# Inverse stage of a spectral convolution: output stores issued by ScalarE instead of SyncE

**Trace summary.** The page is one execution under the profiler, slowest core; times in us unless marked ns, Lnnn a source line. Parts: engine busy times, 40 slices in busy tenths (PEclk is TensorE's granted clock), DMA queues, the critical chain, the costliest instruction groups (busy, mean ns, idle before and its releaser), DMA issues.

```text
span 2894.2 us, 90920 instructions
## 1 busy us (share of the span) xinstructions
PE 2329.6 (80%) x39936; PEld 2225.8 (77%) x39936; DVE 1600.4 (55%) x2310; ACT 1107.1 (38%) x1169; POOL 306.6 (11%) x1241
## 2 busy tenths in 40 slices
PE   7999999999999934545554454456999999999999
PEld 7999999999999934444444444456998888988988
DVE  5555555555555423534444444445776766766767
ACT  2444444444444424343334333332332323322323
POOL 2323323232332200000000000000000000000000
PEclk9999999999999966656576666657999999999999
DMA  7666777666677698989999998989999999999998
GB/s 196 194 201 191 210 223 209 194 193 191 194 225 218 169 218 282 319 284 318 298 289 292 322 290 287 306 270 342 358 367 378 370 369 375 385 361 365 372 374 310
DMA packets 385278, 818.14 MB, mean 283 GB/s; under 512 B 9744, under 2 KB 140816, under 8 KB 370576
## 3 DMA queue, kind: packets, MB, share of 16 engines
q1 hardware_dynamic: 318608, 741.81, 76.4%
q10 hardware_dynamic: 66272, 70.29, 8.9%
HBM read 541.53 MB, written 270.53 MB: 281 GB/s over the span
## 4 chain that ended last, share of the span: by engine, by line
PE 76%; issue 11%; DMA 9%; ACT 1%; SPq 1%; ACTq 1%; DVE 1%; POOL 0%; DVEq 0%; POOLq 0%
PE ps L961 17%; PE ps L869 16%; PE ps L882 16%; PE ps L973 13%; PE ps L936 12%; DMA wring<-L_conv_weights_imag_dram 7%; PE ps L896 1%; PE ps L898 1%; DMA f_spectrum<-arena 1%; ACTq L770 1%; DMA g_spectrum<-arena 1%; ACT arena L802 1%; PE ps L897 1%; DMA arena<-f_spectrum 0%; DMA wring<-in_x_dram 0%
## 5 line engine op out<-in xcount | busy, mean ns | idle before, releaser
L936 PE MATMUL ps<-arena,wring 128*32 128x64 f32 x16640 | 448.8, 296 | 476.4 <-issue 364.9
L936 PEld LDWEIGHTS ps<-arena,wring 128*32 128x32 f32 x16640 | 417.5, 168 | 507.6 <-issue 499.4
L961 PE MATMUL ps<-tab,arena 128*64 128x128 f32 x8192 | 515.3, 280 | 47.0 <-issue 33.7
L869 PE MATMUL ps<-tab,wring 128*128 128x128 f32 x4096 | 538.9, 277 | 13.8 <-ACT arena L735 11.8
L746 ACT ACTIVATE arena<-ps,stat 128x390 f32<-128x390 f32 (+1 forms) x384 | 342.6, 893 | 490.4 <-PE ps L882 490.4
L848 ACT ACTIVATE arena<-ps,small 128x1024 f16<-128x1024 f32 x256 | 285.2, 1114 | 629.7 <-PE ps L961 629.7
L882 PE MATMUL ps<-tab,arena 128*128 128x130 f32 x4096 | 522.1, 275 | 0.2 <-DVE arena L575 0.2
L961 PEld LDWEIGHTS ps<-tab,arena 128*64 128x64 f32 x8192 | 453.1, 139 | 74.0 <-issue 48.3
L869 PEld LDWEIGHTS ps<-tab,wring 128*128 128x128 f32 x4096 | 496.2, 193 | 14.1 <-issue 14.1
L690 DVE SCALAR_TENSOR_TENSOR arena<-ps,small,arena 128x1024 f16<-128x1024 f32 x256 | 328.6, 1284 | 293.1 <-ACT arena L848 293.1
L882 PEld LDWEIGHTS ps<-tab,arena 128*128 128x128 f32 x4096 | 489.7, 191 | 0.5 <-ACT arena L735 0.4
(11 more groups left out here) (34 smaller groups left out, 464.5 us busy)
## 6 DMA issues: line engine op xcount, KB each, us to landing
wring<-in_x_dram SPq DMA_DIRECT2D x128, 1024.0 KB, 14.6
out_dram<-wring SPq DMA_DIRECT2D x63, 2048.0 KB, 17.1
wring<-L_conv_weights_real_dram SPq DMA_DIRECT2D x32, 2080.0 KB, 18.2
wring<-L_conv_weights_imag_dram ACTq DMA_DIRECT2D x32, 2080.0 KB, 22.1
g_spectrum<-arena SPq DMA_DIRECT2D x32, 2080.0 KB, 22.3
arena<-g_spectrum SPq DMA_DIRECT2D x128, 520.0 KB, 11.5
f_spectrum<-arena SPq DMA_DIRECT2D x30, 2080.0 KB, 13.5
arena<-f_spectrum SPq DMA_DIRECT2D x15, 4160.0 KB, 27.2
```

The costliest lines, as they stand in the source:

```text
L869: ins = nc.tensor.matmul(ps_t[n][:, c * P:c * P + P], x1[j % XR][:, 4 * n + c], dft_h, start=True, stop=True)
L936: ins = nc.tensor.matmul(ps_g[(m * GPQ + n) % 4][OH * k:OH * k + OH, y - n * GK], w_sb[:, m % 2, :, k * KY + y], planes[:, s::2 - s, k, :, ...
L961: ins = nc.tensor.matmul(ps_v[n % 2][KH * r:KH * r + KH, b, :, o], g3[:, s, o, n * CB + b, r:r + KH], table.rearrange("p (h m) -> p h m", ...
```

**Timings so far.**

| what | value |
|---|---|
| time, median of 3 runs | 2899.74 us (2896.87 to 2903.57) |
| profiled execution: time, span | 2896.14 us, 2894.2 us |
| TensorE (PE) busy over the span | 2329.6 us (80%) |
| VectorE (DVE) busy over the span | 1600.4 us (55%) |
| ScalarE (ACT) busy over the span | 1107.1 us (38%) |
| queue q1 (SyncE): bytes, share of 16 DMA engines' span | 741.81 MB, 76.4% |
| queue q10 (ScalarE): bytes, share | 70.29 MB, 8.9% |
| store of a slot, issue to landing, median | 17.1 us |

**Reference program.**

```python
def _L0_conv_ref(x, weights_real, weights_imag, bias):
    x_freq = jnp.fft.rfft2(x, norm='ortho')              # x: (32, 64, 128, 128) float32
    x_seg = x_freq[:, :, :n_heads * mpx, :].reshape(Bn, C, n_heads, mpx, freq_W)
    w = weights_real.astype(jnp.complex64) + 1j * weights_imag.astype(jnp.complex64)
    out_top = jnp.einsum('bihxy,hioxy->bohxy', x_seg, w)  # 4 heads, 64 -> 64 channels, 16 x 65
    out_top = out_top.reshape(Bn, cout, n_heads * mpx, freq_W)
    out_freq = jnp.pad(out_top, ((0, 0), (0, 0), (0, freq_H - n_heads * mpx), (0, 0)))
    x_out = jnp.fft.irfft2(out_freq, s=(Hn, Wn), norm='ortho')
    return x_out + bias
...
x = x + _L0_conv_ref(_gn(x), L0_conv_weights_real, L0_conv_weights_imag, L0_conv_bias)
```

**Patch.** The stores of the inverse stage go from SyncE's program to ScalarE's. ScalarE issues the store of slot j of a quad after the activation of the second unit behind that slot's last one (the store of the last slot after the second activation of the next quad), waiting first for the sum `o_added`. SyncE keeps the loads: for each slot it waits for the store's semaphore and loads the next quad's input. The order of computation on TensorE and VectorE is not touched.

```diff
-            def store_out(i, j):
-                sp.wait_ge(o_added, i * BODY3 + (j + 1) * UC3)
-                sp.dma_start(rows(out, i, j, 0, UB), x3[:, j]).then_inc(stored[j], 16)
...
-            def out_quad(t, s, more=True):
+            def next_quad(t, s, more=True):

                 i = t * 2 + s
                 for j in range(XS3):
-                    store_out(i, j)
-                    if j > 0:
-                        sp.wait_ge(stored[j - 1], (i + 1) * 16)
-                        load_x3(i + 1, j - 1)
                     if j == XS3 - 1 and more:
                         sp.wait_ge(v_done, (i + 1) * BODY3)
                         load_g3(t + 1, s)
-                sp.wait_ge(stored[XS3 - 1], (i + 1) * 16)
-                load_x3(i + 1, XS3 - 1)
+                    sp.wait_ge(stored[j], (i + 1) * 16)
+                    load_x3(i + 1, j)
...
-            act.wait_ge(scale_step, 5)
-            for n in range(BODY3):
-                high_v(0, n)
-            with act.Fori(1, ITER3) as i:
+            def store_out(i, j):
+
+                act.wait_ge(o_added, i * BODY3 + (j + 1) * UC3)
+                act.dma_start(rows(out, i, j, 0, UB), x3[:, j]).then_inc(stored[j], 16)
+
+            def split_quad(i, first=False):
                 for n in range(BODY3):
                     high_v(i, n)
+                    j = (n - 1) // UC3 - 1
+                    if n % UC3 == 1 and j >= 0:
+                        store_out(i, j)
+                    elif n % UC3 == 1 and not first:
+                        store_out(i - 1, XS3 - 1)
+
+            act.wait_ge(scale_step, 5)
+            split_quad(0, first=True)
+            with act.Fori(1, ITER3) as i:
+                split_quad(i)
+            for n in range(UC3):
+                act.wait_ge(o_added, ITER3 * BODY3 - UC3 + n + 1)
+                act.dma_start(rows(out, ITER3 - 1, XS3 - 1, n * CB, n * CB + CB),
+                              x3[:, XS3 - 1, n * CB:n * CB + CB]).then_inc(stored[XS3 - 1], 16)
```

More of the change, by code:

```diff
@@ L250, in steps_of, with rows @@
                 step(NH - 1, j)
+        def rows(t, i, j, lo, hi):
+            quad = t[j * UB + lo:j * UB + hi, bass.ds(i * OQ, OQ)]
+            return quad.rearrange("b c (g h) w -> (c g) b (h w)", h=H0)
         @block.sync
@@ L306, in _ @@
                     refill(i, j)
-            def rows(t, i, j, lo, hi):
-                quad = t[j * UB + lo:j * UB + hi, bass.ds(i * OQ, OQ)]
-                return quad.rearrange("b c (g h) w -> (c g) b (h w)", h=H0)
             def load_x3(i, j, lo=0, hi=UB):
@@ L424, in out_quad @@
                         load_g3(t + 1, s)
-                sp.wait_ge(stored[XS3 - 1], (i + 1) * 16)
-                load_x3(i + 1, XS3 - 1)
+                    sp.wait_ge(stored[j], (i + 1) * 16)
+                    load_x3(i + 1, j)
             with sp.Fori(0, PAIR3 - 1) as t:
                 for s in range(2):
[L430 to L438, removed]
+                    next_quad(t, s)
+            next_quad(PAIR3 - 1, 0, more=False)
             for j in range(XS3):
```

**Forecast.** The prediction took TensorE to pace the inverse stage, with 0 us removed or added on the path that sets the end. It summed 2899.7 + 6 x 0.5 to about 2903 us, between 2889 and 2935 us.

**Effect.** The kernel needs nearly the same time, 0.16% less.

| | before | after |
|---|---|---|
| time, median of 20 runs each | 2898.86 us (2893.03 to 2904.83) | 2894.40 us (2890.60 to 2904.97) |
| ratio to before, 95% interval | | 0.9984 [0.9976, 0.9992] |
| profiled execution: time, span | 2896.14, 2894.2 us | 2904.97, 2903.2 us |
| span up to the first inverse matmul | 1983.4 us | 1993.5 us |
| from there to the end (inverse stage) | 910.8 us | 909.7 us |

The change makes the kernel 0.16% faster. The profiled execution of after happens to be its slowest of 20, so the two spans can't be compared as a whole: up to the first inverse matmul both programs do the same work, and there lie 10.1 us between them. The stage that was changed is 1.1 us shorter.

The account below looks back on a forecast made before the run.

Parts of the forecast that it names:

- The place and the slack: Inverse stage: TensorE paces it at 3.34 us per unit; a 0.40 us issue fits ScalarE's 2.15 us idle time.
- The only exposed term: Six TensorE loop turns of the inverse stage, about 5.6 us each: may move a microsecond or so either way.
- the half microsecond added per turn: At the six TensorE loop turns: 0.5 us more each, for a second queue that competes.
- one store, of the last slot of a quad: Inverse stage: VectorE's add ends at 2441.93, ScalarE's activation at 2442.69, so the store starts about 0.8 us later.
- The rival: Inverse stage: code too late with two data queues full, 4% of 907 us, giving 2937 us; slower had chance 0.38.

**Why the prediction was half right.**

**The place and the slack were right.** The prediction said that TensorE paces the stage at 3.34 us per unit, and that an issue of 0.4 us fits into ScalarE's idle time. In the profile after, the issue takes 0.38 us, the unit still takes 3.34 us and the stretch of 150 us has TensorE busy 144.75 us at a granted clock of 0.98. Apart from the loop turns, moving the stores to ScalarE neither shortened nor lengthened the work on the path: the inverse stage takes 909.5 and 909.7 us in two profiles after, and 910.8 us before.

**The only exposed term was the right one, and its sign was wrong.** The prediction named the six turns of TensorE's loop as all that could move and gave each half a microsecond more, for a second queue that competes: 2903 us. Measured were 2894.4 us against 2898.86, ratio 0.9984 [0.9976, 0.9992], so inside the range of 2889 to 2935 us, which is wide enough to hold a move either way, but below the time before and not above it. The step that failed is the half microsecond added per turn. The turns became cheaper: with SyncE's stores they cost 33.7, 33.9 and 33.9 us in three profiles, with ScalarE's 32.0, 31.5 and 32.2 us, 0.3 us less per turn. With the rest of the kernel left out, the stage alone took 938.62 us with ScalarE's stores and 940.62 us with SyncE's, in four runs each whose ranges overlap.

**The main cause that the runs show** is therefore the loop turns: 1.9 us less idle time over six turns, in a stage that took 910.8, 911.9 and 912.0 us from its first matmul to the end in three profiles with SyncE's stores and 909.7, 909.5 and 910.0 us in three with ScalarE's. That a turn's price depends on the data queued around it is shown: with SyncE's stores cut to a quarter the six turns fell from 33.9 to 23.3 us, with the loads cut to a quarter too to 16.8 us, and the stage from its first matmul to the end from 912.0 to 898.7 and 886.1 us.

What TensorE waits for is in the DMA packets of the traces. In all 54 turns of the nine profiles, it goes on 1.7 us after a packet of 16 KB on the instruction queue q8 has landed, and that packet takes 0.9 to 1.3 us with much data or little. (At the first turn of the kernel before, the wait begins at 2198.54 us, the packet starts at 2202.33 and lands at 2203.29, and the matmul starts at 2204.99.) What varies is when the packet starts: on average 2.9 to 3.0 us behind the beginning of the wait with SyncE's full stores, 2.6 to 2.7 us with ScalarE's, 2.0 us with ScalarE's two units later, 1.1 us with a quarter of SyncE's stores and 0.1 us with a quarter of the loads too. The 0.3 us that a turn became cheaper are, within 0.1 us, this earlier start. The prediction was thus right that code which comes over the DMA engines sets the price of a turn, and wrong that a second queue would make it come later. The Trainium skill, "Runtime: NRT & Kernel Launch", section "Instruction fetch mechanics", says that a taken branch to code outside the window held has the code fetched by DMA before the engine goes on. This trace agrees: the waits stand where the loop turns back, and each ends behind such a packet.

**What the prediction overlooked** is that SyncE was not on time with its stores. It read one store, of the last slot of a quad, sent 0.03 us after its sum, and concluded that ScalarE would be 0.8 us later (in that place ScalarE sends it 0.2 us after the sum, as its issue does not wait for the running activation to end). The store of the third slot, the last one ahead of the turn, was another matter: its sum ended at 2190.73 us and SyncE, waiting for an earlier store to land, sent it at 2196.93 us. In 18 turns of three profiles SyncE sent it 1.3 to 6.6 us ahead of the turn, ScalarE always 7.6 us ahead. The table sorts the turns by this distance. SyncE's are from the kernel before, the same kernel with ScalarE's waits for the sums added, and the stage alone; ScalarE's are from two profiles of the changed kernel and one of the stage alone.

| third slot's store, ahead of the turn | turns | mean start of the last code packet, behind the beginning of the wait | mean idle time at the turn |
|---|---|---|---|
| 1.3 to 3.2 us (SyncE) | 5 | 3.5 us | 6.2 us |
| 4.2 to 5.5 us (SyncE) | 7 | 2.9 us | 5.5 us |
| 5.8 to 6.6 us (SyncE) | 6 | 2.7 us | 5.3 us |
| 7.6 us (ScalarE) | 18 | 2.6 us | 5.3 us |

That fits the earlier store as the cause, with nothing added by a queue of its own: at like distance both issuers have 5.3 us. It is not shown. With ScalarE's stores sent two units later, 3.6 to 5.1 us ahead of the turn, which should have brought the dear turns back, the turns cost 28.0 us in all, less than anywhere else with full stores; but there late loads held TensorE up for 2.0 to 3.4 us ahead of each turn, so the run does not tell.

**The rival did not happen.** The strongest case against was that code comes too late when two data queues are full together, as in the mixing stage, and 2937 us. Its reading of the mixing stage holds: in the profile before, the 107 of the 114 waits there that exceed 1 us each end 1.2 to 1.7 us after a 16 KB packet on q8 has landed. But it does not carry over. In the inverse stage after the change q10 and q1 are both busy at 368 GB/s, and TensorE has, beside the six turns, one issue wait of 0.6 us. What the rate of the DMA engines shows is that a second queue brings no bytes: 368 GB/s before and after, in a stretch of 150 us each. The Trainium skill, "DMA: Bandwidth & Descriptors", section "Issuing engines are not separate DMA queues", says that transfers issued by different engines run on the same 16 DMA engines and interleave, and that only issue time is saved. On the rate this trace agrees; the time won here is idle time at the loop turns.

**What stays open.** The stage gives about 2 us; the medians differ by 4.5 us in 20 runs each and by 2.1 us in a second series (2894.83 against 2896.97 us, 0.9986 [0.9975, 0.9998]). There the kernel before with only ScalarE's waits added, whose stores had not moved, took 2895.32 us, which these runs tell apart from neither. Ahead of the first inverse matmul, where the code is the same, four profiles have 1983.4, 1993.5, 1985.3 and 1989.1 us. Whether the 2.5 us by which the first difference exceeds the stage is this spread or an effect of the changed program on earlier stages, these runs do not say. Nor do they isolate why the code packet starts earlier with ScalarE's stores: the earlier store fits and is not shown.

**What to carry to other kernels.**

Where an engine that paces a stage has no slack, moving DMA issues bought here only what its exposed waits pay; look for those first, and price them by cutting the traffic around them rather than by guessing at queues. One issuing program that waits for landings between its stores sends later stores late, and one store read from the timeline does not show it: compare each store's issue with the end of the sum that it waits for. Before delaying a store to fill a gap, count the whole round of store, landing, load and landing: here 6.7 us of delay cost 19 us.

**What the runs showed of the hardware.**

A loop turn of TensorE costs far more beside full DMA engines than beside quiet ones: 5.65 us of idle time each at 371 GB/s, 2.8 us at 158 GB/s, in a loop body of 107 us of work. The wait ends 1.7 us after a 16 KB packet of code has landed, in 54 turns of 54. There is a second price on top: behind 5.93 us of idle time 32 matmuls took 3.65 us instead of 1.97, at a granted clock of 0.52 (for the most part the lower of the two levels, 1.2 GHz); behind 2.79 us they took 1.97, at 1.00 (2.4 GHz). The granted clock of the stretch from 150 to 800 us is 0.98 with all the data and 0.99 with a quarter of it.
